# A planner with traced costs, gate and up weights in eight tensors, and expert numbers loaded elsewhere

## The chip, the cores and the metric

The kernel runs on one core of a Trainium2 chip. The metric is the device time of one execution in microseconds (us). TensorE is called PE in the profile (PEld its weight loads, PEq its sequencer), VectorE DVE, ScalarE ACT, GpSimd POOL, and SyncE, which only issues DMAs here, SP.

## What is computed

16 sequences of 512 tokens with 256 features pass through half a mixture-of-experts network, a linear attention, and half a mixture-of-experts network again. Both networks have the same weights: 16 experts of width 128, of which each token takes four out of the two best groups of four, and two shared experts that all tokens pass.

```
x = x + 0.5 * ffn(layernorm(x)); x = x + attention(layernorm(x)); x = x + 0.5 * ffn(layernorm(x))

ffn, one sequence at a time:
  scores = sigmoid(x2d @ router_weight.T); sc = scores + e_bias
  the two best groups of four experts (sum of a group's two best sc), then the four best experts in them: tidx
  tw = scores at tidx, normed to a sum of 2.5
  routed = sum over the four of tw * ((silu(x @ gate_w[e].T) * (x @ up_w[e].T)) @ down_w[e].T)
  return routed + (silu(x @ sh_gate_w.T) * (x @ sh_up_w.T)) @ sh_down_w.T

attention, each of the 16 sequences by itself:
  q, k = softplus(gelu(x @ w1.T + b1) @ w2.T + b2); v, g = gelu(x @ w.T + b)
  out = ((q k^T) v * SCALE + v) * z * g; return out @ p_w.T + p_b
```

## The kernel before

**Routings.** A network on one sequence is a "routing": 32 of them, 0 to 15 the first network, 16 to 31 the second. The last two are dense: all 16 experts are computed for all 512 tokens. The other 30 are sparse. For each token and each of its four experts, POOL's indirect DMA (`scatter`, L1480, 16 DMAs to a routing) writes the normed token, as float16 high and low halves, into a row of `xd` that belongs to that expert. 30 sparse routings are done in six stages (4, 6, 6 and 5, 5, 4 of them). When all rows of a stage are in `xd`, SP reads them back transposed (`xload`, L968) in units of 512 rows: 72 "units of four" (four experts with 128 rows each) and 72 "units of two" (two experts with 256 rows). Which experts a unit holds depends on the data: a small table `tab` has their numbers.

**A unit on PE.** `gate` and `up` are each a product with float16 high and low halves in three matmuls (`three`, L991 to 997) for each of the two halves of the 256 features, so in a unit of four each is 8 groups of three matmuls of 128 columns, in a unit of two 4 groups of 256. `down` (L1124) has two halves of two float32 matmuls each. ACT makes the silu (L1341) and takes `down` out of PSUM (L1348), DVE multiplies gate and up (L1734), SP stores the rows, POOL gathers four rows to each token (L1494, 16 DMAs to a routing), and DVE combines them (L1773). Shared experts and dense ones use 512 columns at a time (L1084, L1085, L1089; `down` at L1145, L1156).

**The expert's address.** The number of an expert is loaded from `tab` into a register of PE's sequencer by a TENSOR_LOAD (`find_experts`, L1061 to 1067). The address of a weight tile is then worked out on PE's queue, ahead of the matmul that reads it: `w_of` (L1075) picks expert `e` from a tensor that holds high (or low) halves of all 18 experts, gate and up, and both feature halves. The call for the next unit's experts stands in `up` of the unit before, ahead of its last group (`find_next`, L1069 to 1073, called in `gate_or_up`, L1078 to 1100):

```
if m and a == n - 1:
    find_next(g)
last = three(ps[:, c], [(w_of(gu_hi, e, m, k), w_of(gu_lo, e, m, k), xp[:, k], xp[:, KT + k])
                        for k in range(KT)])
```

**Weights.** At the start gate and up weights are loaded (`wload`, L907), transposed by PE (`turn_w`, L999), and split into a high half by ACT (`w_hi`) and a low half by DVE (`w_lo`, L1522), through a ring of eight staging buffers, one expert at a time.

**The order.** The order on all engines is made when the kernel is built, by `Plan` (from L117): a list of pieces (`gate` of a unit, `scatter` of a routing's quarter, `proj` of a sequence) with what each waits for (`lay_out`, L227). `put_in_order` (L440) takes again and again the piece that could begin first by the costs in `WEIGHT` and `MOVES` (L120 to 131), with ranks for ties; `could_begin` (L417) has the free time of the engine, of PSUM banks and of other buffers, and `put` (L459) adds the cost, and `landed = end + 0.25` (L475) for a semaphore to arrive. A unit of four has 0.12 more for `gate` and `up` (L471). Each engine then walks its pieces in that order, so PE and the others execute in the planner's order whatever the real durations are, and semaphores hold what must wait.

The second network's routing of a sequence begins when the attention of that sequence has ended, and the attention when the first network's sum of that sequence has been gathered and combined. So work of both networks and of attention lies side by side for most of the span, in one queue to each engine.

Of the kernel before, what the change touches and what calls it, by code (L numbers as in the profile page):

```python
# [14 lines left out]
P = 128  # L15
# [69 lines left out]

def unit_tables():
# [28 lines left out]
class Plan:  # L115
# [6 lines left out]
        PE=dict(turn_w=0.5, small=0.4, turnR=0.95, logits=0.75, rank=0.25, turn_tab=0.3, gate=1.36, up=1.36, down=0.89, dense_down=0.89,  # L122
                turnA=0.95, proj=2.65, second=3.5, gproj=1.36, kv=1.85, z=0.5, apply=1.85, regroup=0.95, out=4.4),
        ACT=dict(small_hi=0.6, w_hi=0.6, w_copy=0.6, norm=2.1, normA=2.1, xs_hi=1.05, xtf_hi=1.03, xtf_lo=1.03, sigmoid=0.9,
                 silu=0.62, yev=0.62, xta_hi=1.2, gelu=2.0, absolute=1.05, exp=2.1, ln=2.1, gate_gelu=1.9, ot=1.6),
        POOL=dict(rootR=1.7, rootA=1.7, scatter=5.1, gather=5.1),
        DVE=dict(small_lo=0.6, w_lo=0.69, group_p=0.5, stats=1.85, xs_lo=1.25, scores=0.8, groups=1.85, experts=2.3,
                 slots=1.5, weights=2.2, count_big=3.0, pick_big=2.4, count_rest=3.2, table_cols=3.6, table=0.3, prod=0.7, shared_sum=0.7, combine=3.3,
                 statsA=1.85, xta_lo=1.4, add_bias=1.4, gate_bias=0.7, finish=1.25,
                 dense_weights=1.6, dense_sum=1.1, kv_mask=0.45, mix=3.0, gate_out=1.45, residual=1.4))  # L130
    MOVES = dict(wload=0.8, load=1.6, store=1.6, zero_rows=5.5, xload=3.2, ystore=0.85, scatter=1.7, gather=1.7)
# [29 lines left out]
    def __init__(self, split, n_ffn):  # L161
# [20 lines left out]
        self.split, self.n_weights, self.n_ffn = split, len(split), n_ffn  # L182
# [44 lines left out]
    def lay_out(self):  # L227
        piece = self.piece
        for n in range(self.n_weights):
            pw = n == self.n_weights - 1  # L230
            piece("wload", n, *[("next", "wload", n - 1)] * (n > 0), *[("turn_w", n - RING_W)] * (n >= RING_W))
# [227 lines left out]
    def put(self, p, at):  # L459
# [15 lines left out]
        landed = end + 0.25  # L475
# [48 lines left out]
def macaron(nc, x, q_w1, q_b1, q_w2, q_b2, k_w1, k_b1, k_w2, k_b2, v_w, v_b, g_w, g_b, p_w, p_b,  # L524
            router_w, e_bias, gate_w, up_w, down_w, sh_gate_w, sh_up_w, sh_down_w, out):
    ctx = ExitStack()
    with ctx:
# [9 lines left out]
        groups = [("gu", E), ("gu", E + 1), ("dn", E)]  # L537
        groups += [g for e in range(0, E, 2) for g in (("gu", e), ("gu", e + 1), ("dn", e))]
        N_FFN = len(groups)
        groups += [("at", a) for a in (K1, Q1, V, G)]  # L540
        groups += [("at2", a) for a in (K2, Q2)] + [("pw", 0)]
        split = [kind in ("gu", "at") for kind, _ in groups]
        plan = Plan(split, N_FFN)
# [3 lines left out]
        gu_hi = sb("gu_hi", [P, NE, 2, KT, P], F16)  # L547
        gu_lo = sb("gu_lo", [P, NE, 2, KT, P], F16)
# [243 lines left out]
        def blocks_of(n):  # L792
            kind, i = groups[n]
            st = staging[n % RING_W]
            if kind in ("gu", "dn"):
# [5 lines left out]
        def resident(n):  # L801
            kind, i = groups[n]
            if kind == "gu":
                return [t[:, i].rearrange("p m k o -> p (m k o)") for t in (gu_hi, gu_lo)]
# [83 lines left out]

        def quarters(n, b):
# [11 lines left out]
        def _(sp):  # L901
# [5 lines left out]
            def wload(n):  # L907
                if n >= RING_W:
                    sp.wait_ge(w_turned, n - RING_W + 1)
# [80 lines left out]
        def _(pe):  # L990
# [8 lines left out]
            def turn_w(n):  # L999
                if groups[n][0] == "pw":  # L1000
                    pe.wait_ge(p_grouped, 2)
                else:
                    pe.wait_ge(w_loaded[n % RING_W], loads_of[n])
# [868 lines left out]
```

## Time and profile before

| what | value |
|---|---|
| median of 3 runs (lowest, highest) | 1797.33 us (1797.11, 1799.44) |
| the profiled execution, its own time | 1798.92 us |
| span of its trace | 1797.0 us |
| mean granted clock of PE | 0.975 of full |
| PE busy, matmuls | 92%, 12429 |
| DVE, POOL, ACT busy | 61%, 58%, 51% |
| DMA | 343.39 MB, mean 191 GB/s |

Busy time is the time in which at least one instruction of the engine runs, so matmuls that overlap are counted once. The span starts and ends with the first and last recorded instruction; the profiled execution's own time is 1.9 us longer. A row of a timeline has the start, the duration and, in brackets, the idle time before it with what ended it; "issue" stands for time in which the engine waited for nothing that the profile shows. PEldq and PEq are PE's sequencer: register operations and loads to registers stand in its rows and are not counted as busy.

### The profile page before, as it was taken

How to read it: one execution, taken by the hardware profiler on the slowest of the kernel's cores; microseconds unless marked ns; L12 is line 12 of the kernel's file. 1: busy time of each engine (PE TensorE's matmuls, PEld its weight loads, DVE VectorE, ACT ScalarE, POOL GpSimd, SP SyncE). 2: the span in 40 equal slices, each digit the busy share in tenths (PEclk: the TensorE clock that was granted, in tenths of full speed). 3: DMA queues.
4: the chain of work that ended last, by engine and by line, in shares of the span. 5: the costliest groups of instructions: out<-in, count | busy, mean ns of one | idle time of the engine just before them, and what ended most of it. 6: DMA issues, size and time to landing. Idle time of an engine off the chain costs nothing.

```text
span 1797.0 us, 39890 instructions
## 1 busy us (share of the span) xinstructions
PE 1647.4 (92%) x12429; PEld 1255.9 (70%) x12429; DVE 1094.9 (61%) x3414; ACT 912.3 (51%) x1388; POOL 1041.8 (58%) x1187
## 2 busy tenths in 40 slices
PE   5766999999999999999999999999999999898998
PEld 4434767767777777777777777777787777676565
DVE  4775465674565656657645654765655776443787
ACT  6323434434675564665656756656566656322111
POOL 3477764677736557737346446355366676733673
PEclk9978999999999999999999999999999999999999
DMA  9637988999856866869467668477577799998452
GB/s 291 226 118 178 242 246 220 238 266 227 214 130 180 197 163 179 196 148 226 109 165 203 150 169 204 105 196 189 131 199 193 191 255 214 247 208 233 149 171 80
DMA packets 502899, 343.39 MB, mean 191 GB/s; under 512 B 333592, under 2 KB 471984, under 8 KB 502704
## 3 DMA queue, kind: packets, MB, share of 16 engines
q1 hardware_dynamic: 456436, 214.92, 49.0%
q0 software_dynamic: 46080, 125.89, 25.0%
q8 instruction: 116, 1.90, 0.5%
q14 instruction: 79, 0.65, 0.1%
q10 hardware_dynamic: 188, 0.03, 0.0%
HBM read 96.37 MB, written 168.82 MB: 148 GB/s over the span
## 4 chain that ended last, share of the span: by engine, by line
PE 40%; POOL 21%; DVE 11%; issue 11%; SPq 7%; DMA 6%; ACT 3%; DVEq 0%; POOLq 0%; ACTq 0%
POOL xd L1480 10%; POOL yg L1494 9%; PE bank L1141 6%; SPq L968 5%; PE bank L994 5%; PE bank L996 4%; PE bank L995 4%; PE bank L1194 4%; PE bank L1156 3%; DMA yg<-yd,idx 3%; PE bank L1084 3%; PE bank L1085 3%; PE bank L1089 3%; DVE xb L1773 2%; PE bank L1145 2%
## 5 line engine op out<-in xcount | busy, mean ns | idle before, releaser
L1480 POOL DMA_INDIRECT xd<-xs,idx x480 | 481.6, 1003 | 452.8 <-DVE idx L1631 140.8
L1494 POOL DMA_INDIRECT yg<-yd,idx x480 | 476.3, 992 | 215.0 <-issue 151.4
L994 PE MATMUL bank<-xtp,gu_hi 128*128 128x128 f16 (+1 forms) x1728 | 372.7, 241 | 26.3 <-DMA xtp<-xd 15.5
L995 PE MATMUL bank<-xtp,gu_hi 128*128 128x128 f16 (+1 forms) x1728 | 371.4, 241 | 0.0
L996 PE MATMUL bank<-xtp,gu_lo 128*128 128x128 f16 (+1 forms) x1728 | 369.5, 240 | 0.0
L1734 DVE SCALAR_TENSOR_TENSOR h<-bank,h 128x512 f32<-128x512 f32 x240 | 165.5, 690 | 284.0 <-PE bank L996 194.2
L1141 PE MATMUL bank<-dn,h 128*128 x1152 | 310.7, 393 | 19.7 <-DVE h L1734 9.9
L1348 ACT ACTIVATE ybuf<-bank 128x512 f32<-128x512 f32 x288 | 171.4, 595 | 292.4 <-PE bank L1141 272.2
L1341 ACT ACTIVATE h<-bank 128x512 f32<-128x512 f32 x240 | 142.2, 597 | 302.3 <-PE bank L1089 160.1
L1141 PEld LDWEIGHTS bank<-dn,h 128*128 128x128 f32 x1152 | 203.3, 192 | 68.3 <-issue 41.1
L1773 DVE SCALAR_TENSOR_TENSOR xb<-yg,comb,xb 128x256 f32<-128x256 f32 x480 | 195.2, 477 | 86.3 <-DMA yg<-yd,idx 86.1
L994 PEld LDWEIGHTS bank<-xtp,gu_hi 128*128 x1728 | 171.5, 99 | 56.2 <-issue 35.8
L995 PEld LDWEIGHTS bank<-xtp,gu_hi 128*128 x1728 | 172.0, 100 | 27.7 <-issue 1.4
L996 PEld LDWEIGHTS bank<-xtp,gu_lo 128*128 x1728 | 171.6, 99 | 8.1
L1145 PE MATMUL bank<-dn,h 128*128 128x256 f32 x512 | 128.9, 396 | 28.5 <-DVE h L1734 17.5
L1084 PE MATMUL bank<-xtf,gu_hi 128*128 128x512 f16 x312 | 120.8, 387 | 12.4 <-ACT xtf L1322 7.0
L1145 PEld LDWEIGHTS bank<-dn,h 128*128 128x128 f32 x512 | 94.4, 194 | 48.5 <-DVE h L1734 22.5
L1085 PE MATMUL bank<-xtf,gu_hi 128*128 128x512 f16 x312 | 120.4, 386 | 0.0
L1194 PE MATMUL bank<-at,act 128*128 128x256 f32 x512 | 117.0, 382 | 1.8 <-DVE kqx L1777 1.8
L1194 PEld LDWEIGHTS bank<-at,act 128*128 128x128 f32 x512 | 95.5, 190 | 14.8 <-issue 2.1
L1089 PE MATMUL bank<-xtf,gu_lo 128*128 128x512 f16 x312 | 94.2, 384 | 0.4 <-issue 0.2
L1296 ACT ACTIVATE xn<-xb,shift,rstd 128x256 f32<-128x256 f32 x128 | 66.3, 591 | 44.9 <-POOL shift L1464 33.4
(238 smaller groups left out, 2768.9 us busy)
## 6 DMA issues: line engine op xcount, KB each, us to landing
yd<-ybuf SPq DMA_DIRECT2D x144, 256.0 KB
yd<-ybuf SPq DMA_DIRECT2D x288, 128.0 KB
xr<-xb SPq DMA_DIRECT2D x30, 512.0 KB
xb<-xr SPq DMA_DIRECT2D x30, 512.0 KB, 5.6
xb<-in_attn_x_dram SPq DMA_DIRECT2D x16, 512.0 KB, 4.6
out_dram<-xb SPq DMA_DIRECT2D x16, 512.0 KB
xd<-xs,idx POOLq DMA_INDIRECT x480
yg<-yd,idx POOLq DMA_INDIRECT x480
```

The costliest lines, as they stand in the source:

```text
L994: pe.matmul(out_ap, a_hi, b_hi, start=(i == 0), stop=False)
L995: pe.matmul(out_ap, a_hi, b_lo, start=False, stop=False)
L996: last = pe.matmul(out_ap, a_lo, b_hi, start=False, stop=(i == n - 1 and not more))
L1084: pe.matmul(ps[:], gu_hi[:, e, m, k], rows_t[:, 0, k], start=(k == 0), stop=False)
L1085: pe.matmul(ps[:], gu_hi[:, e, m, k], rows_t[:, 1, k], start=False, stop=False)
L1141: last = pe.matmul(dst, h[:, g % RING_H, c], w, start=True, stop=True)
L1145: last = pe.matmul(dst, h[:, (g - 1 + s) % RING_H, c], dn[:, E + s, :], start=(s == 0), stop=(s == SHARED - 1))
L1194: last = pe.matmul(dst, act32[:, i, k, t * P:(t + 1) * P], at2[:, (K2, Q2)[i], k], start=(k == 0), stop=(k == KT - 1))
L1348: act.activation(flat(ybuf[:, t % RING_Y]), down_ps[k % DOWNS][:], ACT.Copy).then_inc(yev_done, 1)
L1480: pool.indirect_dma_start(out=xd[buffer_of[q]][:, :], out_offset=bass.IndirectOffsetOnAxis(ap=idx[:, r % SEQS, t, k:k + 1], axis=0), in_=x ...
L1494: pool.indirect_dma_start(out=yg[:, half, t % 2, j].bitcast(U32), out_offset=None, in_=yd[buffer_of[q]][:, :], in_offset=bass.IndirectOffs ...
L1773: dve.scalar_tensor_tensor(out=part, in0=yg[:, half, par, j], scalar=comb[:, c % SEQS, t, j:j + 1], in1=part, op0=ALU.mult, op1=ALU.add).t ...
```

## The change

Four things are changed together.

1. The planner's costs: nearly all entries in `WEIGHT` and `MOVES`, the addition for units of four (0.12 to 0.05) and the time for a semaphore to land (0.25 to 0.35). The rule itself stays. The order on all engines is laid anew by it.
2. Routed gate and up weights lie in eight tensors (high or low, gate or up, feature half) with the expert as the first index behind the partition, instead of two. The shared experts' weights have tensors of their own.
3. `find_next` is gone. The load of a unit's experts stands behind the last PE piece ahead of its `gate` that `long_enough` accepts, but not ahead of the `gate` of the unit before.
4. The start-up loads gate and up weights for four experts as a group (`weight_groups`, `four_of`), since a tensor now holds one kind for all experts, and `turn_w` waits for the four transfers of its group.

The diff, cut; the rest of the costs change in the same manner as those shown.

```
     WEIGHT = dict(
-        PE=dict(turn_w=0.5, small=0.4, turnR=0.95, logits=0.75, rank=0.25, turn_tab=0.3, gate=1.36, up=1.36, down=0.89, dense_down=0.89,
-                turnA=0.95, proj=2.65, second=3.5, gproj=1.36, kv=1.85, z=0.5, apply=1.85, regroup=0.95, out=4.4),
+        PE=dict(turn_w=0.45, small=0.4, turnR=0.90, logits=0.62, rank=0.15, turn_tab=0.23, gate=1.31, up=1.31, down=0.87, dense_down=0.87,
+                turnA=1.04, proj=2.60, second=3.47, gproj=1.31, kv=1.79, z=0.45, apply=1.79, regroup=0.88, out=3.91),
...
         POOL=dict(rootR=1.7, rootA=1.7, scatter=5.1, gather=5.1),
...
-    MOVES = dict(wload=0.8, load=1.6, store=1.6, zero_rows=5.5, xload=3.2, ystore=0.85, scatter=1.7, gather=1.7)
+    MOVES = dict(wload=0.8, load=1.6, store=1.6, zero_rows=5.5, xload=3.4, ystore=0.85, scatter=1.87, gather=1.87)
...
-            weight += 0.12 if unit[0] == "pair" and self.is_quad(unit[1]) else 0.0
+            weight += 0.05 if unit[0] == "pair" and self.is_quad(unit[1]) else 0.0
...
-        landed = end + 0.25
+        landed = end + 0.35
...
-            piece("turn_w", n, ("wload", n), *[("turn_w", n - 1)] * (n > 0), *[("group_p", n)] * pw)
+            piece("turn_w", n, ("wload", four_of(self.groups, n)[-1]), *[("turn_w", n - 1)] * (n > 0), *[("group_p", n)] * pw)
...
-        groups += [g for e in range(0, E, 2) for g in (("gu", e), ("gu", e + 1), ("dn", e))]
+    for e in range(0, E, 4):
+        groups += [("gu", e + j) for j in range(4)] + [("dn", e), ("dn", e + 2)]
...
-        gu_hi = sb("gu_hi", [P, NE, 2, KT, P], F16)
-        gu_lo = sb("gu_lo", [P, NE, 2, KT, P], F16)
+        gu = [[[sb(f"gu_{hl}{m}{k}", [P, E, P], F16) for k in range(KT)] for m in range(2)] for hl in range(2)]
+        gu_shared = [sb(f"gu_shared_{hl}", [P, SHARED, 2, KT, P], F16) for hl in range(2)]
...
+        def long_enough(step):
+            name, key = step
+            if name in ("gate", "up"):
+                kind, i = plan.units[key][:2]
+                return kind != "pair" or not plan.is_quad(i)
+            return name in ("down", "dense_down", "proj", "second", "gproj", "kv", "apply", "out", "turnR")
...
-            def find_next(g):
-                kind, i = plan.units[g + 1][:2] if g + 1 < len(plan.units) else (None, None)
-                if kind == "pair" and 2 * i != stage[plan.stage_of_tile(2 * i)]["tile"]:
-                    find_experts(i)
-            def w_of(tensor, e, m, k):
-                return tensor[:, bass.ds(e, 1), m, k].rearrange("p e o -> p (e o)")
+            pe_steps = [step for step in plan.steps if plan.engine[step[0]] == "PE"]
+            found_after = {}
+            for p in range(1, plan.pairs):
+                if 2 * p != stage[plan.stage_of_tile(2 * p)]["tile"]:
+                    at = pe_steps.index(("gate", unit_of_pair[p])) - 1
+                    while not long_enough(pe_steps[at]) and pe_steps[at] != ("gate", unit_of_pair[p - 1]):
+                        at -= 1
+                    found_after.setdefault(pe_steps[at], []).append(p)
+            def then_find(name, piece):
+                def with_finds(key):
+                    piece(key)
+                    for p in found_after.get((name, key), ()):
+                        find_experts(p)
+                return with_finds
+            def w_of(hl, e, m, k):
+                return gu[hl][m][k][:, bass.ds(e, 1)].rearrange("p e o -> p (e o)")
```

In the program as built, PE's fused address operations (printed as ISA) fall from 2160 to 864: of the 1728 of `gate` and `up` 432 are left, one for each expert of a unit, and the 432 of `down` stay. Single register operations rise from 1728 to 3024. The number of matmuls stays.

PE's queue before, at the end of `up` of a unit of four, around the load of the next unit's experts (the one at 605 us of the trace; `xtp` are the unit's rows, `gu_hi` and `gu_lo` the weights, `tab` the table of experts):

```order
L994 ISA
L994 MATMUL bank<-xtp,gu_hi 128x128
L995 MATMUL bank<-xtp,gu_hi 128x128
L996 REGISTER_ALU
L996 MATMUL bank<-xtp,gu_lo 128x128
L1065 TENSOR_LOAD tab
L994 ISA
L994 MATMUL bank<-xtp,gu_hi 128x128
L995 MATMUL bank<-xtp,gu_hi 128x128
L996 REGISTER_ALU
```

PE's queue of the change at a load before a unit of four (L1093 is the load, L1021 to L1023 are `three`, L1178 is `down`, `dn` its weights):

```order
L1178 ISA
L1178 MATMUL bank<-dn,h 128x256
L1178 ISA
L1178 MATMUL bank<-dn,h 128x256
L1093 TENSOR_LOAD tab
L1021 ISA
L1021 MATMUL bank<-xtp,gu 128x128
L1022 MATMUL bank<-xtp,gu 128x128
L1023 REGISTER_ALU
L1023 MATMUL bank<-xtp,gu 128x128
L1021 REGISTER_ALU
L1021 MATMUL bank<-xtp,gu 128x128
```

The load has moved from between two groups of one unit to behind a `down` half, and the second group's address is an addition. Over the whole program, the instruction ahead of a load was, before, a matmul of 128 columns in a unit of four 53 times, of 256 columns in a unit of two 58 times, of 512 columns 28 times, and something else 5 times. It is now a routed `down` 44 times, a shared one 19 times, L1023 at 256 columns 25 times, L1128 at 512 columns 24 times, a `turnR` transposition 12 times, L1023 at 512 columns 5 times, at 128 columns 4 times, and other attention or routing work 11 times.

POOL's queue before, around the gathers of the first sums (L1480 scatters rows of routings of the next stage, L1494 gathers rows of the first stage for the sum of a sequence, 16 DMAs to a sequence; the four rows between are the layernorm of the attention that follows):

```order
L1480 DMA xd<-xs,idx 51200x512 x8
L1494 DMA yg<-yd,idx 128x256 x16
L1480 DMA xd<-xs,idx 51200x512 x4
L1494 DMA yg<-yd,idx 128x256 x8
L1456 TENSOR_TENSOR veps<-mv,ln_eps 128x4
L1457 TENSOR_TENSOR minus_mean<-mv,minus_one 128x4
L1461 TENSOR_TENSOR rstd<-veps,minus_half 128x4
L1464 TENSOR_TENSOR shift<-minus_mean,rstd 128x4
L1494 DMA yg<-yd,idx 128x256 x8
L1480 DMA xd<-xs,idx 51200x512 x4
L1494 DMA yg<-yd,idx 128x256 x4
```

The same stretch of POOL's queue in the change, where L1518 is the scatter and L1532 the gather:

```order
L1518 DMA xd<-xs,idx 51200x512 x16
L1532 DMA yg<-yd,idx 128x256 x16
L1518 DMA xd<-xs,idx 51200x512 x12
L1532 DMA yg<-yd,idx 128x256 x8
L1494 TENSOR_TENSOR veps<-mv,ln_eps 128x4
L1495 TENSOR_TENSOR minus_mean<-mv,minus_one 128x4
L1499 TENSOR_TENSOR rstd<-veps,minus_half 128x4
L1502 TENSOR_TENSOR shift<-minus_mean,rstd 128x4
L1532 DMA yg<-yd,idx 128x256 x8
L1518 DMA xd<-xs,idx 51200x512 x8
L1532 DMA yg<-yd,idx 128x256 x12
```

More scatters stand ahead of and between the first gathers. Counted from the program's start, the scatter DMAs ahead of the first, second, third and fourth sum's first gather were 196, 200, 204 and 256, and are 212, 224, 232 and 240; for the fifth and sixth sum they are 288 both before and now.

## Rows read from the trace of the kernel before

**Rows 1.** Page, busy time, share of the span and instructions of each engine.

```profile
PE 1647.4 (92%) x12429; PEld 1255.9 (70%) x12429; DVE 1094.9 (61%) x3414; ACT 912.3 (51%) x1388; POOL 1041.8 (58%) x1187
```

**Rows 2.** Windows: length, busy PE PEld DVE ACT POOL, PE's clock, DMA share, GB/s.

```profile
0.00:180.00 180.00, 117.76 (x789) 77.48 (x790) 117.57 (x487) 69.72 (x119) 104.45 (x154) 0.89 0.67 203
180.00:1620.00 1440.00, 1361.59 (x10760) 1068.77 (x10757) 854.45 (x2650) 812.85 (x1220) 843.56 (x938) 0.99 0.78 194
1620.00:1797.00 177.00, 168.06 (x884) 109.69 (x884) 122.89 (x277) 29.75 (x50) 93.83 (x96) 0.98 0.54 158
```

**Rows 3.** Page, the chain that ended last, shares by engine.

```profile
PE 40%; POOL 21%; DVE 11%; issue 11%; SPq 7%; DMA 6%; ACT 3%; DVEq 0%; POOLq 0%; ACTq 0%
```

**Rows 4.** Waits: engine and line, what ended them, us in total, times, longest.

```profile
POOL xd L1480 <- DVE idx L1631: 140.8, 13, 25.3
...
DVE xb L1773 <- DMA yg<-yd,idx: 86.1, 27, 8.5
...
PE bank L994 <- issue: 8.9, 21, 0.8
```

**Rows 5.** Line L1065: count, ns min/median/max, first and last start.

```profile
L1065 PEldq TENSOR_LOAD <-tab x144: 327/541/1725, 158.2 to 1650.1; - x144
```

**Rows 6.** PE's timeline in two units of four, 602.7 to 606.

```profile
602.77 0.22 PE L994 MATMUL bank<-xtp,gu_hi 128*128 128x128 f16 x1
602.82 0.22 PE L995 MATMUL bank<-xtp,gu_hi 128*128 128x128 f16 x1
...
602.93 0.22 PE L994 MATMUL bank<-xtp,gu_hi 128*128 128x128 f16 x1
...
603.67 0.23 PE L994 MATMUL bank<-xtp,gu_hi 128*128 128x128 f16 x1 [0.40 <-DVE h L1734]
...
603.90 0.23 PE L994 MATMUL bank<-xtp,gu_hi 128*128 128x128 f16 x1
...
604.14 0.23 PE L994 MATMUL bank<-xtp,gu_hi 128*128 128x128 f16 x1
...
605.06 0.22 PE L996 MATMUL bank<-xtp,gu_lo 128*128 128x128 f16 x1
605.78 0.23 PE L994 MATMUL bank<-xtp,gu_hi 128*128 128x128 f16 x1 [0.50 <-issue]
```

**Rows 7.** PE's timeline, a `down` half and the `gate` of a unit of two.

```profile
609.87 1.03 PE L1141 MATMUL bank<-dn,h 128*128 x4
610.73 0.27 PE L994 MATMUL bank<-xtp,gu_hi 128*128 128x256 f16 x1
610.84 0.27 PE L995 MATMUL bank<-xtp,gu_hi 128*128 128x256 f16 x1
...
611.06 0.27 PE L994 MATMUL bank<-xtp,gu_hi 128*128 128x256 f16 x1
```

**Rows 8.** PE's lines by form: busy us, mean ns, idle before, releasers.

```profile
L994 PE MATMUL bank<-xtp,gu_hi 128*128 128x128 f16 x1152 | 212.1, 222 | 13.0 <-issue 7.1 <-DMA xtp<-xd 5.0 <-DVE h L1734 0.4
...
L994 PE MATMUL bank<-xtp,gu_hi 128*128 128x256 f16 x576 | 160.7, 279 | 13.2 <-DMA xtp<-xd 10.4 <-issue 1.9 <-DVE h L1734 0.9
```

**Rows 9.** Register operations on PE's queue at L994 and L996.

```profile
L994 PEldq FUSED_REGOPS  x1728: 46/46/46, 161.9 to 1657.5; - x192
...
L996 PEldq ALU_OP  x1728: 32/32/42, 162.0 to 1657.6; - x192
```

**Rows 10.** Timeline of PE's weight loads in the stretch of rows 6.

```profile
603.68 0.10 PEld L995 LDWEIGHTS bank<-xtp,gu_hi 128*128 x1
603.75 0.10 PEld L996 LDWEIGHTS bank<-xtp,gu_lo 128*128 x1
603.90 0.10 PEld L994 LDWEIGHTS bank<-xtp,gu_hi 128*128 x1
```

**Rows 11.** Page, POOL's scatters: busy us, mean ns, idle before.

```profile
L1480 POOL DMA_INDIRECT xd<-xs,idx x480 | 481.6, 1003 | 452.8 <-DVE idx L1631 140.8
```

**Rows 12.** Line L1522, the low halves of gate and up weights.

```profile
L1522 DVE SCALAR_TENSOR_TENSOR gu_lo<-bank,gu_hi x18: 678/690/693, 13.4 to 48.8; 128x512 f16<-128x512 f32 x18
```

More of the change, by code:

```diff
@@ L83, in stages, with weight_groups, four_of @@
     return out
+def weight_groups():
+    groups = [("gu", E), ("gu", E + 1), ("dn", E)]
+    for e in range(0, E, 4):
+        groups += [("gu", e + j) for j in range(4)] + [("dn", e), ("dn", e + 2)]
+    n_ffn = len(groups)
+    groups += [("at", a) for a in (K1, Q1, V, G)]
+    groups += [("at2", a) for a in (K2, Q2)] + [("pw", 0)]
+    return groups, n_ffn
+def four_of(groups, n):
+    kind, i = groups[n]
+    return range(n - i % 4, n - i % 4 + 4) if kind == "gu" and i < E else range(n, n + 1)
 def unit_tables():
@@ L126 @@
+        ACT=dict(small_hi=0.6, w_hi=0.50, w_copy=0.50, norm=1.98, normA=1.98, xs_hi=0.95, xtf_hi=0.91, xtf_lo=0.91, sigmoid=0.30,
+                 silu=0.50, yev=0.50, xta_hi=1.10, gelu=2.0, absolute=0.95, exp=1.95, ln=1.95, gate_gelu=1.9, ot=1.56),
         POOL=dict(rootR=1.7, rootA=1.7, scatter=5.1, gather=5.1),
[L127 to L130, printed above, removed]
@@ L131 @@
-    MOVES = dict(wload=0.8, load=1.6, store=1.6, zero_rows=5.5, xload=3.2, ystore=0.85, scatter=1.7, gather=1.7)
+        DVE=dict(small_lo=0.6, w_lo=0.60, group_p=0.5, stats=1.85, xs_lo=1.14, scores=0.80, groups=1.83, experts=2.27,
+                 slots=1.38, weights=2.20, count_big=3.0, pick_big=2.4, count_rest=3.2, table_cols=1.40, table=0.3, prod=0.61, shared_sum=0.61, combine=3.17,
+                 statsA=1.85, xta_lo=1.21, add_bias=1.21, gate_bias=0.61, finish=1.25,
+                 dense_weights=1.6, dense_sum=0.79, kv_mask=0.34, mix=3.03, gate_out=1.34, residual=1.32))
@@ L181, in __init__ @@
         assert len(self.tables) == self.pairs
-        self.split, self.n_weights, self.n_ffn = split, len(split), n_ffn
+        self.groups, self.n_ffn = weight_groups()
+        self.split, self.n_weights = [kind in ("gu", "at") for kind, _ in self.groups], len(self.groups)
         self.lay_out()
@@ L794, in blocks_of @@
             st = staging[n % RING_W]
+            if kind == "gu" and i < E:
+                return [staging[j % RING_W][:, (i % 4) * P:(i % 4 + 1) * P] for j in four_of(groups, n)]
             if kind in ("gu", "dn"):
@@ L1002, in turn_w @@
                 else:
[L1003 removed]
+                    for j in four_of(groups, n):
+                        pe.wait_ge(w_loaded[j % RING_W], loads_of[j])
                 side_is_free(pe, "turn_w", n)
@@ L1261, in _ @@
             pe.wait_ge(consts_ready, CONSTS)
-            plan.walk(dict(turn_w=turn_w, small=small, turnR=turnR, logits=logits, rank=rank, turn_tab=turn_tab,
-                           gate=gate_, up=up, down=down, dense_down=dense_down, turnA=turnA, proj=proj, second=second_, gproj=gproj,
-                           kv=kv_, z=z, apply=apply, regroup=regroup, out=out_))
+            pieces = dict(turn_w=turn_w, small=small, turnR=turnR, logits=logits, rank=rank, turn_tab=turn_tab,
+                          gate=gate_, up=up, down=down, dense_down=dense_down, turnA=turnA, proj=proj, second=second_, gproj=gproj,
+                          kv=kv_, z=z, apply=apply, regroup=regroup, out=out_)
+            plan.walk({name: then_find(name, piece) for name, piece in pieces.items()})
         @block.scalar
```

40 lines of the change are left out of this document (18 added, 22 removed).

## The prediction

> **What bounds the kernel now.** I read the whole first, then stages, the chain, the waits, then TensorE piece by piece. The busy row [rows 1] puts PE at 92% of 1797.0 us; the next engine, DVE, at 61%. The windows [rows 2] split this: PE idles 180 − 117.76 = 62.2 us in the first 180 us, 78.4 in the next 1440, 8.9 in the last 177. So after start-up PE idles 87.3 us, at a granted clock of 0.99 and 0.98 (2.4 GHz): that is the room for a better order alone. The chain that ended last [rows 3] says how much of shorter PE work reaches the end: PE 40% and issue 11%, against POOL 21%, DVE 11%, SP's queue 7%, DMA 6%. In the waits [rows 4], POOL's scatters wait for the routing's `idx` (140.8 us, 13 times), and DVE's combine for gathered rows (86.1 us, 27 times). So PE sets the end in long stretches, and between them a loop of routing, scatter, expert work, gather and attention does.
>
> **Part (a), the expert-number loads.** There are 144 on PE's queue: median 541 ns, shortest 327, longest 1725 [rows 5]. By the printed order 58 stand in `up` of a unit of two, 53 in `up` of a unit of four, 28 in 512-column work, 5 elsewhere; 138 of them move (six are a stage's first). Behind one in a unit of four PE runs dry: the matmul at 605.06 is the last, the next begins at 605.78, and 0.50 us of that is idle put to issue [rows 6]. Plain spacing there is 0.055 (602.77 to 602.82), so this load costs 0.72 − 0.055 = 0.665: the idle of 0.50 and 0.165 more that the last matmul's drain hides. The waits have 8.9 us of it in 21 gaps [rows 4], so all of it is 8.9 + 21 x 0.165 = **12.4 us**.
>
> In the new order 44 loads stand behind a routed `down`, 19 behind a shared one, most others behind 256 or 512 columns; four are left behind 128x128 matmuls. The two matmuls of a `down` half keep PE at work for 0.86 us (609.87 to 610.73 [rows 7]): more than the median load, less than the longest. What remains I scale from long units as they are: 1.9 us of issue at 256 columns [rows 8] over 58 loads makes 4.5 us for 138. Ends: 0 if all are covered; 12.4 x 138/53 = 32 us, a loss of 20, if each shows as in units of four. The nearest rows are those of long units: 12.4 − 4.5, so **−8 us of PE time**. SP's queue carries none of these loads.
>
> **Part (b), the registers.** Of 1728 fused address operations at L994, 46 ns each, 432 stay and 1296 become one addition, 32 ns as at L996 [rows 9]; matmuls and weight loads stay equal in number. Where the queue runs ahead, groups of three 128-column matmuls start 0.166 us apart (602.77, 602.93) and this costs nothing. Where it does not, they start 0.235 apart (603.67, 603.90, 604.14) [rows 6]. PE's weight loads show why: the next comes 0.07 us behind an addition, 0.15 behind a fused operation (603.68, 603.75, 603.90) [rows 10]. How many groups are so paced comes from L994 at 128x128 [rows 8]: each row lasts 0.222 us, so a group adds 0.166 to the 212.1 us of busy time if the next overlaps it, and 0.222 if not; 212.1 = 0.166 x 1152 + 0.056 x n gives n = 373. Less 144 that are the last of a `gate` or `up` (72 units of four) and 21 ahead of gaps, some 208 are paced, and lose 208 x (0.235 − 0.166) = 14.4 us. Three quarters of the fused operations go, so at most 10.8 us come back; if only the 14 ns between the two durations do, 208 x 0.75 x 0.014 = 2.2 us. Between them, nearer the middle because the weight loads favour the upper: **−6 us**. Groups of 256 columns need 3 x 0.11 = 0.33 us (610.73 to 611.06 [rows 7]) and are not paced: nothing.
>
> The Trainium skill, "TensorE: Matmul & The Clock Gate", section "Wait — 56ns, not 53.3ns?", speaks against this part: with hardware decode off a MATMUL takes the sequencer some 62 ns. By it a group would take 3 x 62 + 46 + 32 = 264 ns before and 250 after, still paced, and the part would be worth 2 us. This trace disagrees: matmuls start 55 ns apart, and paced groups 235.
>
> **What of PE's 14 us reaches the end.** The chain runs over PE and issue for 51% of the span [rows 3]. The other half of the saving turns into longer waits on POOL or DVE. Half of 14 is **−7 us**, ends 0 and −14.
>
> **Part (c), the new order.** Nearly every cost in the planner's table falls to a traced length (PE `gate` 1.36 to 1.31, `out` 4.4 to 3.91), the semaphore's landing grows from 0.25 to 0.35, and all engines walk another order. POOL's own costs are left (1.7, 5.1). The room is 87.3 us of idle PE [rows 2], but the same rule places the pieces, POOL's transfers last as long as before (1003 ns each for 480 scatters [rows 11]), and the loop's waits of 140.8 and 86.1 us stay unless routing comes earlier. No row prices an order. Its ends are −87 and, if a sum slips, the +28 of the rival below; I choose **−8 us**, under a tenth of the room, as the first stages' wait for rows can shrink but not go.
>
> **Parts at nothing.** Gate and up weights now come four experts at a time, and a transposition waits for four transfers. Their last low halves are made by about 49.5 us (L1522, 18 times, from 13.4 to 48.8 [rows 12]) and the first routed load is issued at 158.2 [rows 5]: over 100 us of cover. Were it gone, a wait for three more weight groups would show once at the start, at one group per (48.8 − 13.4) / 17 = 2.1 us some 6 us. Eight tensors hold the same bytes.
>
> **Sum.** −7 − 8 = −15 on the profiled execution, 1798.92 to 1783.9. That one is 1.6 us over the median of 1797.33, so the median becomes **1782 us**. A measurement here can tell 0.2%, 3.6 us, from no change. The forecast's own range is 1773 to 1791: a quarter to three quarters of PE's 14 (3.5 to 10.5) and 2.5 to 13.5 from the order, together 6 to 24 us.
>
> **Rivals.** First, *PE binds throughout*: all 14 us reach the end, and the order gives twice my choice, 16 us. 1797.3 − 30 = 1767. For it: PE at 92%, 0.99 clock, 1361.59 of 1440 us busy [rows 2]. Against: half of the chain is not PE.
>
> Second, *nothing passes*: the loop over POOL, DVE and DMA (21 + 11 + 6 + 7%) [rows 3] sets each stage's end, PE's savings become waits for scattered rows, and the order is worth nothing: 1797. For it: DVE's 86.1 us for gathered rows. Against: 40% of the chain on PE, and PE's idle after 180 us is only 5%.
>
> Third, *slower: scatters stand ahead of gathers*. On POOL the first sum's gathers now stand behind 212 scatters instead of 196, the second's behind 224 instead of 200, the third's behind 232 instead of 204; the fourth's behind 240 instead of 256. At 1.003 us each [rows 11] the first three sums can begin 16 to 28 us later, and with them the first attentions, on which second-half routings wait. If the delay of 28 is not made up, the time is 1797 + 28 − 14 = 1811. It decides where the fourth sum's gathers also begin later than before, for all that they have 16 fewer scatters ahead. For it: POOL is 21% of the chain, and waits for scatter inputs are its largest. Against: POOL idles 42% of the span [rows 1], and PE has routed and shared work to fill that time.
>
> That the change does not do what it says is excluded by the printed order: loads, additions and scatters stand where told.
>
> **How the numbers follow.** Forecast 0.52, first rival 0.20, second 0.13, third 0.15. The range 1765 to 1802 holds forecast, first and second rival, and a small part of the third (a delay of which two thirds are made up). Forecast and first rival are faster by over 0.2%: 0.72. The second is within 0.2%: 0.13. The third is slower: 0.15.
>
> **What would show it.** (a): the 21 issue gaps ahead of L994's successor fall to a few, under 5 us. (b): paced groups in units of four fall from 0.235 to under 0.2 us apart. (c): PE's idle after 180 us falls below 80 us. The share passed on: the span falls by more or less than half of PE's busy and issue time saved. The third rival: the first gathers start later, and DVE's wait for gathered rows grows past 100 us. The prediction is wrong in mechanism if the gaps stay and the time falls, or the gaps go and it does not.

## The result and the profile after

The change is slower: median 1803.95 us of 20 runs (1795.13 to 1810.69) against 1794.75 for the kernel before on the same chips, ratio 1.0047, 95% interval 1.0033 to 1.0062. Forecast was 1782 with a range of 1765 to 1802 and 0.15 for slower, so the change went the other way and ended above the range. The profiled execution took 1800.43 us, 1.5 us longer than that of before, so it shows less of the loss than the medians do; where a reading rests on the difference, a second trace of the change (1809.68 us) is named beside it.

The page after (busy row and chain), to set against [rows 1, 3]:

```profile
PE 1639.0 (91%) x12429; PEld 1250.1 (70%) x12429; DVE 1098.3 (61%) x3414; ACT 898.7 (50%) x1380; POOL 1052.9 (59%) x1187
...
PE 38%; POOL 28%; issue 12%; DVE 9%; DMA 5%; SPq 4%; ACT 3%; POOLq 0%; DVEq 0%; ACTq 0%
```

PE is busy 8.4 us less, though not all of that can be put to the edits: the second trace of the change has 1642.4 us, and e2 below, which has neither of PE's savings, 1638.7. In the chain PE and issue have kept their share (51% before, 50% now), and POOL's has grown from 21% to 28%. The windows after, columns as in [rows 2]:

```profile
0.00:180.00 180.00, 122.60 (x840) 82.79 (x841) 123.35 (x506) 72.46 (x122) 107.66 (x157) 0.87 0.69 211
180.00:1620.00 1440.00, 1356.24 (x10755) 1065.43 (x10753) 857.01 (x2644) 798.65 (x1213) 853.36 (x939) 0.99 0.79 194
1620.00:1798.00 178.00, 160.21 (x839) 101.90 (x837) 117.90 (x264) 27.54 (x47) 91.90 (x93) 1.00 0.52 148
```

After start-up PE idles 83.8 + 17.8 = 101.6 us; before it was 87.3. Over the whole span PE is 8.4 us less busy and 9.9 us more idle (159.5 against 149.6): what PE saved has turned into idle PE, and 1.5 us more. Waits after, against [rows 4]:

```profile
POOL xd L1518 <- DVE idx L1669: 237.3, 11, 28.3
...
DVE xb L1811 <- DMA yg<-yd,idx: 76.5, 27, 8.6
...
PE bank L1178 <- ACT ybuf L1386: 26.5, 17, 7.5
...
PE bank L1021 <- issue: 1.9, 7, 0.6
```

The issue gaps ahead of gate and up fell from 8.9 to 1.9 us, as the loads' move should make them. The 237.3 us of waits for `idx`, 140.8 before, overstate the growth, as a wait goes to whichever line ended last: before, another 140.3 us stood under the neighbouring L1634. All of POOL's idle time ahead of scatters grew from 452.8 to 468.1 us. New at the top of PE's own list is the wait for ACT to take `down` out of PSUM: 26.5 us, where it was 6.4.

One such wait can be followed to its root, in the trace of the change from 412 to 428 us. DVE, POOL, ACT and PE in turn:

```profile
412.06 0.38 DVE L1579 BATCH_NORM_AGGREGATE mv<-bn 128x2 f32<-128x6 f32 x4
...
421.85 1.15 POOL L1532 DMA_INDIRECT yg<-yd,idx  x1 [0.30 <-issue]
423.02 0.22 POOL L1494 TENSOR_TENSOR veps<-mv,ln_eps 128x4 f32<-128x4 f32 x1
...
424.95 2.07 ACT L1334 ACTIVATE kqx<-xb,shift,rstd 128x256 f32<-128x256 f32 x4 [6.64 <-POOL shift L1502]
426.93 0.57 ACT L1386 ACTIVATE ybuf<-bank 128x512 f32<-128x512 f32 x1
...
427.75 2.07 PE L1178 MATMUL bank<-dn,h 128*128 x4 [7.47 <-ACT ybuf L1386]
```

The windows around it, columns as above:

```profile
420.00:430.00 10.00, 2.53 (x7) 1.79 (x7) 5.03 (x20) 2.70 (x6) 8.01 (x11) 0.50 1.11 296
430.00:440.00 10.00, 10.00 (x90) 8.19 (x89) 4.53 (x17) 6.61 (x9) 7.72 (x8) 0.87 0.77 202
```

The first attention's variance is ready at about 412.4 us. POOL's four small operations on it stand behind scatters and gathers in its queue (the two order excerpts of POOL ahead of the prediction show this very place: 16, 16, 12 and 8 DMAs, where it was 8, 16, 4 and 8) and begin at 423.02. ACT's norm waits, the eviction behind the norm on ACT's queue waits, and PE idles 7.47 us. PE's granted clock is 0.50 (1.2 GHz) in the ten microseconds of that gap and 0.87 in the next ten, so work after the gap also runs slower: a `down` half took 1.03 us at 412.47 and takes 2.07 here. Before, the same operation waited 4.2 us:

```profile
404.40 0.38 DVE L1541 BATCH_NORM_AGGREGATE mv<-bn 128x2 f32<-128x6 f32 x4
...
408.96 0.22 POOL L1456 TENSOR_TENSOR veps<-mv,ln_eps 128x4 f32<-128x4 f32 x1
```

The second trace of the change has the same gap, 8.10 us at 428.39. It is one hole; what follows shows that it is not the whole loss.

### The profile page after: what moved, and what is told of

Its sections match the earlier page's. It is cut to its first block, busy times and chain, and to the rows that moved or that the text cites. A ratio compares the mean times of both kernels' runs of the same rounds, so it can differ in the third digit from the quotient of the medians.

```text
span 1798.5 us, 39912 instructions
## 1 busy us (share of the span) xinstructions
PE 1639.0 (91%) x12429; PEld 1250.1 (70%) x12429; DVE 1098.3 (61%) x3414; ACT 898.7 (50%) x1380; POOL 1052.9 (59%) x1187
## 4 chain that ended last, share of the span: by engine, by line
PE 38%; POOL 28%; issue 12%; DVE 9%; DMA 5%; SPq 4%; ACT 3%; POOLq 0%; DVEq 0%; ACTq 0%
POOL yg L1532 15%; POOL xd L1518 12%; PE bank L1178 7%; PE bank L1021 5%; PE bank L1023 5%; PE bank L1022 4%; PE bank L1231 3%; PE bank L1182 3%; DVE xb L1811 2%; DMA yg<-yd,idx 2%; SPq L995 2%; PE bank L1125 2%; PE bank L1126 2%; PE bank L1128 2%; DVE h L1772 1%
## 5 line engine op out<-in xcount | busy, mean ns | idle before, releaser
L1518 POOL DMA_INDIRECT xd<-xs,idx x480 | 493.5, 1028 | 468.1 <-DVE idx L1669 237.3
L1532 POOL DMA_INDIRECT yg<-yd,idx x480 | 476.2, 992 | 180.8 <-issue 143.1
L1021 PE MATMUL bank<-xtp,gu 128*128 128x128 f16 (+1 forms) x1728 | 368.1, 239 | 10.1 <-DMA xtp<-xd 4.4
L1022 PE MATMUL bank<-xtp,gu 128*128 128x128 f16 (+1 forms) x1728 | 367.9, 239 | 0.0
L1023 PE MATMUL bank<-xtp,gu 128*128 128x128 f16 (+1 forms) x1728 | 367.0, 239 | 0.0
L1178 PE MATMUL bank<-dn,h 128*128 x1152 | 308.7, 391 | 40.1 <-ACT ybuf L1386 26.5
L1178 PEld LDWEIGHTS bank<-dn,h 128*128 128x128 f32 x1152 | 202.8, 191 | 92.0 <-issue 65.2
L1811 DVE SCALAR_TENSOR_TENSOR xb<-yg,comb,xb 128x256 f32<-128x256 f32 x480 | 195.3, 479 | 76.5 <-DMA yg<-yd,idx 76.5
L1021 PEld LDWEIGHTS bank<-xtp,gu 128*128 x1728 | 169.8, 98 | 35.7 <-issue 19.0
L1022 PEld LDWEIGHTS bank<-xtp,gu 128*128 x1728 | 170.0, 98 | 23.2 <-issue 0.5
L1023 PEld LDWEIGHTS bank<-xtp,gu 128*128 x1728 | 169.8, 98 | 8.1 <-issue 0.2
L1182 PE MATMUL bank<-dn,h 128*128 128x256 f32 x512 | 130.6, 400 | 25.7 <-DVE h L1772 13.2
L1125 PE MATMUL bank<-xtf,gu_shared 128*128 128x512 f16 x248 | 98.1, 395 | 10.3 <-ACT xtf L1360 7.0
L1126 PE MATMUL bank<-xtf,gu_shared 128*128 128x512 f16 x248 | 98.3, 396 | 0.0
L1193 PE MATMUL bank<-dn,h 128*128 128x256 f32 x256 | 66.9, 385 | 11.7 <-DVE h L1772 11.7
```

Of the source, the lines that this page charges most:

```text
L1021: pe.matmul(out_ap, a_hi, b_hi, start=(i == 0), stop=False)
L1022: pe.matmul(out_ap, a_hi, b_lo, start=False, stop=False)
L1023: last = pe.matmul(out_ap, a_lo, b_hi, start=False, stop=(i == n - 1 and not more))
L1178: last = pe.matmul(dst, h[:, g % RING_H, c], w, start=True, stop=True)
L1182: last = pe.matmul(dst, h[:, (g - 1 + s) % RING_H, c], dn[:, E + s, :], start=(s == 0), stop=(s == SHARED - 1))
L1518: pool.indirect_dma_start(out=xd[buffer_of[q]][:, :], out_offset=bass.IndirectOffsetOnAxis(ap=idx[:, r % SEQS, t, k:k + 1], axis=0), in_=x ...
```

## The experiments

All ratios are against the kernel before on the same chip, with 95% intervals, five rounds each. The chips differ (medians of before from 1793.68 to 1798.11 us on those of e1 to e18), so a few us between traces of two chips mean nothing.

| run | order of the pieces | loads, registers | start-up | ratio |
|---|---|---|---|---|
| the change | its own | new | by four | 1.0047 (1.0033 to 1.0062) |
| e18, the change again | its own | new | by four | 1.0039 (1.0024 to 1.0054) |
| e1 | of before | new | by four | 1.0062 (1.0029 to 1.0094) |
| e2 | new costs | of before | single | 1.0021 (1.0000 to 1.0041) |
| e3 | the change, 0.12 | new | by four | 1.0037 (1.0019 to 1.0055) |
| e4 | old costs | new | by four | 1.0037 (1.0017 to 1.0058) |
| e5 | of before | loads new | single | 1.0021 (0.9998 to 1.0043) |
| e6 | old costs | of before | by four | 1.0053 (1.0026 to 1.0080) |
| e7 | the change | loads new | by four | 1.0074 (1.0049 to 1.0099) |
| e8 | the change | registers new | by four | 1.0068 (1.0042 to 1.0094) |
| e9 | that of e6 | of before | single | 1.0050 (1.0023 to 1.0076) |
| e10 | e4's start, then of before | new | by four | 0.9988 (0.9966 to 1.0010) |
| e11 | old costs, 0.26 | of before | single | 1.0252 (1.0222 to 1.0282) |
| e12 | three entries mended | new | by four | 0.9960 (0.9937 to 0.9982) |
| e13 | the change, 0.34 | new | by four | 1.0180 (1.0145 to 1.0214) |
| e14 | the change, 0.36 | new | by four | 1.0100 (1.0067 to 1.0133) |
| e15 | mended, 0.34 | new | by four | 1.0024 (1.0003 to 1.0045) |
| e16 | mended, 0.36 | new | by four | 1.0079 (1.0047 to 1.0112) |
| e17 | the change | of before | by four | 1.0058 (1.0029 to 1.0086) |

### Which part is slow: e1 to e4

e1 lays the order of before by a script: the planner takes the pieces in a given sequence, and the rest of the kernel is the change.

```
-            p = best[2]
-            self.open.remove(p)
-            self.put(p, self.could_begin(p))
+            script.pop(at)
+            self.open.remove(p)
+            self.put(p, begin)
```

> The change with the order of before laid piece by piece on every engine (only the start-up's high and low copies of weights keep the new grouping); expert-number loads, eight tensors and register additions are those of the change. Theory S (the loss is in the new order, which puts 3 to 8 more units of expert work ahead of the attention's last product of each sequence on PE's queue): nothing of the loss is here, and PE's shorter work shows alone: 4 to 10 us faster than the kernel before, so 0.994 to 0.998 of it. Theory R (the loss is in the loads' new place, the registers or the start-up by four experts): as slow as the change, 1.003 to 1.006. Theory L (nothing of PE's saving passes, the rest is chance): 0.998 to 1.002.

Measured 1.0062: theory S fell here, or so it seemed. But the trace has the first scatter at 72.4 us, before at 64.4, and its own time, 1802.44 us, is 8.8 over the median of before on that chip: a loss as large as the late start. PE's start-up order of before does not suit weights that come four experts at a time, so this run alone does not tell S from R; e10 below does.

e2 is the old kernel with the new costs, e3 and e4 the change with costs put back:

```
-            weight += 0.05 if unit[0] == "pair" and self.is_quad(unit[1]) else 0.0
+            weight += 0.12 if unit[0] == "pair" and self.is_quad(unit[1]) else 0.0
```

> The kernel before with the change's table of costs, transfer times, 0.05 and 0.35, and nothing else. By the printed order its attention's last products of sequences 10 to 15 have 151, 159, 168, 177, 185, 193 units ahead on PE, before 148, 155, 163, 171, 181, 191. Theory S: PE's 8 us are not saved and 2 to 6 units of some 4 us stand ahead, so 8 to 18 us slower than before, ratio 1.004 to 1.010. Theory R: the same as before, 0.998 to 1.002. Theory L: anything within 1 percent either way.

> The change with one number put back: 0.12 instead of 0.05 for gate and up of a unit of four. By the printed order the last products of sequences 10 to 15 then have 145, 152, 160, 169, 179, 187 units ahead, fewer than before (148 to 191) and than the change (153 to 194). Theory S: attention comes early again, 8 to 20 us faster than the kernel before, ratio 0.989 to 0.996. Theory R: as slow as the change, 1.003 to 1.006. Theory L: no tie to these counts, anything within 1 percent.

> The change with all of the old costs (table, transfers, 0.12 and 0.25). The order is not that of before, since the start-up by four experts shifts it: 150, 157, 165, 173, 184, 194 units ahead of the last products of sequences 10 to 15, two to three more than before. Theory S: some 8 us lost to these units against PE's saving of 4 to 10, so within 0.4 percent of the kernel before, 0.997 to 1.003, and between the first run of this series and the change. Theory R: 1.003 to 1.006. Theory L: anything within 1 percent.

e2 was barely slower (its interval begins at 1.0000), and e3, in which attention comes earliest of all, was about as slow as the change: theory S in its simple form (units ahead of the attention decide) is wrong.

### Loads, registers and start-up one by one: e5 to e8, e17, e18

e5 puts only `find_experts` where the change has it; e6 takes only the start-up by four (an evicted group is written to `gu[hl][:, i - i % 4:i - i % 4 + 4, m, k]`); e7 and e8 undo one part of the change each, e17 both.

```
-                return gu[hl][m][k][:, bass.ds(e, 1)].rearrange("p e o -> p (e o)")
+                return gu[hl][:, bass.ds(e, 1), m, k].rearrange("p e o -> p (e o)")
...
+                    if m and a == n - 1:
+                        find_next(g)
```

> The kernel before, its own order on every engine, its start-up, its two tensors and fused addresses; only the expert-number loads stand where the change puts them (behind the last long piece ahead of the unit's gate). Theory A (the loads' new place costs time): slower than before by 0.3 to 0.6 percent. Theory B (the start-up with groups of four experts costs it): faster, 0.996 to 0.999, since some 5 to 8 us of PE's dry stretches go and about half reaches the end. Theory C (the register additions or the eight tensors cost it): as in B.

> The kernel before with gate and up weights loaded in groups of four experts alone: old costs, expert-number loads inside up as before, two tensors and fused addresses; the planner lays its order anew by the old costs, as in the run with all of the old costs. Theory B (start-up): slower than before by 0.3 to 0.6 percent, and as slow as the run with all of the old costs (1.0037). Theory A or C: this kernel has neither, so 0.998 to 1.002, by which the run with all of the old costs would be 0.2 to 0.5 percent slower than it.

> The change with its order, its places of the loads and its start-up, but the routed gate and up weights in two tensors, so that all 1728 fused address operations are back. Theory C (eight tensors or additions cost time): 0.3 to 0.5 percent faster than the change, 0.999 to 1.002 of the kernel before. Theory A or B: as slow as the change, or slower by up to 6 us where the fused operations pace PE: 1.004 to 1.008.

> The change with its order, registers and start-up, but the expert-number loads back inside up of the unit before, ahead of its last group. Theory A (the loads' new place costs time): 0.3 to 0.5 percent faster than the change, 0.999 to 1.002 of the kernel before. Theory B or C: as slow as the change or slower by up to 6 us, 1.004 to 1.008, since PE runs dry behind the loads again.

> The change with its order and start-up, but the loads back inside up and the weights in two tensors, so both of PE's savings are undone at once. If half of PE's saving of some 13 us reaches the end, as forecast, it is 5 to 9 us slower than the change on the same chip, 1.007 to 1.011 of the kernel before. If all of it reaches the end, 11 to 15 us slower. If nothing does, the same as the change within 2 us.

> The change itself, unaltered, on the same chip as the run with both undone, so that the two can be compared: 1.003 to 1.006 of the kernel before, as measured.

e6 alone is slower by 0.53%: the part that the prediction had costed at nothing. e7 and e8 are no faster than the change, so neither the registers nor the loads' place harms. e17 is 0.19% slower than e18 on its chip (medians 1809.58 and 1805.79): both savings together are worth some 3 to 4 us in the change's order, where 5 to 9 were expected, with intervals wide enough for 0 and for 9. In e5, alone, the loads' move shows neither theory A's loss nor theory B's gain. Its trace shows a rest of what they cost, at the new place, a load behind a `down` half (PE, 762 us):

```profile
762.73 1.13 PE L1156 MATMUL bank<-dn,h 128*128 x4
764.68 0.28 PE L1002 MATMUL bank<-xtp,gu_hi 128*128 128x256 f16 x1 [0.83 <-issue]
```

That load took 1.54 us, and PE was idle for 0.83 us ahead of the next matmul: the 0.86 us of a `down` half [rows 7] cover the median load and not this one.

### The order or the start-up's own work: e9, e10

e9 has everything of before, start-up included, and only the sequence of pieces of e6, by the same script. e10 has the change's parts, up to the first routed gate the sequence of e4, from there on that of before:

```
+        first = begun.steps.index(("gate", begun.unit_of_pair[0]))
...
+        prefix = begun.steps[:first]
+        script = prefix + [p for p in script if p not in set(prefix)]
```

> The kernel before, with its start-up by single experts, its loads and its addresses, but with the order of the run of the start-up alone laid piece by piece on every engine. Theory O (the sequence of pieces after the start-up costs the time, not the start-up's own work): as slow as that run, 1.003 to 1.008 of the kernel before. Theory P (waiting for weights of four experts costs it): as fast as before, 0.998 to 1.002.

> Start-up by four experts, loads and register additions of the change; up to the first routed gate the order is that of the run with all of the old costs (whose first scatter began at 56.3 us, before 64.4), from there on the order of before piece by piece on every engine. Theory O: faster than the kernel before by the earlier start (up to 8 us) and by half of PE's 8 to 12 us that loads and registers give: 0.991 to 0.998. Theory P: slower, 1.003 to 1.007, as all kernels so far with this start-up.

e9 is as slow as e6, so the sequence costs it, and not the work of the start-up: regrouping the weights in the planner made the greedy rule choose otherwise for the rest of the program. e10, with the same start-up and the sequence of before behind it, is level with before, and it has all parts of the change but its order. The sequence is what separates slow from not slow; theory P is out. e1 and e10 differ only in the pieces ahead of the first routed gate, and are 0.74% apart (1.0062 and 0.9988): so e1's loss was its start. e10 misses theory O's range as well: what it should have gained by an earlier first scatter (59.3 us in its trace) and by PE's savings did not come, as its interval ends at 0.34% faster.

### Truer costs or chance: e11 to e16

```
e11   landed = end + 0.25   ->  landed = end + 0.26
e12   pick_big=2.4, count_rest=3.2, table_cols=1.40   ->  pick_big=1.7, count_rest=3.6, table_cols=2.6
e13, e14   the change, landed 0.34 and 0.36;   e15, e16   e12, landed 0.34 and 0.36
```

> The kernel before with the semaphore's landing at 0.26 instead of 0.25 in the planner and nothing else: a change without meaning in itself, but the order changes from early on (units ahead of the last products of sequences 4 and 10: 107 and 154, before 99 and 148). Theory O (orders of this rule differ by chance, and the one of before is among the good ones): 1.001 to 1.008. Theory P: 0.998 to 1.002. If costs nearer to the chip make better orders, this tiny step changes nothing: 0.998 to 1.002.

> The change with the three entries of its table that stand furthest from the traced lengths mended: table_cols 1.40 to 2.6, pick_big 2.4 to 1.7, count_rest 3.2 to 3.6. Theory O: another draw, no tie to how true the costs are: 1.001 to 1.008. Theory T (the change is slower because its table has wrong entries, and truer costs make better orders): 0.994 to 1.000.

> The change with the semaphore's landing at 0.34 instead of 0.35 in the planner, nothing else. Theory O (orders of this rule differ by chance by up to 2 percent, at whatever costs): anywhere in 0.99 to 1.03, not tied to the change's 1.005. Theory T (the wrong entries of the table make bad orders, so every order around them is bad): 1.002 to 1.010.

> The change with the semaphore's landing at 0.36 instead of 0.35, nothing else. Theory O: anywhere in 0.99 to 1.03. Theory T: 1.002 to 1.010.

> The change with the three mended entries (table_cols 2.6, pick_big 1.7, count_rest 3.6), landing at 0.34 instead of 0.35. Theory O: anywhere in 0.99 to 1.03, above 1.0 as likely as below. Theory T (truer costs make better orders): 0.993 to 0.999, as the mended run at 0.35 (0.996).

> The change with the three mended entries, landing at 0.36 instead of 0.35. Theory O: anywhere in 0.99 to 1.03, above 1.0 as likely as below. Theory T: 0.993 to 0.999.

A step of 0.01 us in one cost made the old kernel 2.5% slower, more than theory O had allowed, and the change 0.5 to 1.3% slower than it was (1.0100 and 1.0180 of before). The mended table gave the only kernel clearly faster than before, e12, and two steps beside it gave slower ones: theory T fails at its neighbours. Two of the three mended entries, `pick_big` and `count_rest`, stand the same in the table of before, so they alone cannot be why the change is slower. Mended costs came out lower on average (0.9960, 1.0024, 1.0079 against 1.0047, 1.0180, 1.0100), but three draws each, with a spread as large as the difference, do not settle whether truer costs help.

What a bad sequence does is seen in e11's windows and in when the last attention's output product starts. The row of L1255 (L1292 in the change, L1711 in e9) has first and last start of that product; before, the change, e9, e11 (with its window of 180 to 1620 us), e12, e3:

```profile
L1255 PE MATMUL bank<-pw,soft x256: 379/379/454, 482.6 to 1545.5; 128*128 128x256 f32 x128
```

```profile
L1292 PE MATMUL bank<-pw,soft x256: 378/380/483, 500.4 to 1564.9; 128*128 128x256 f32 x128
```

```profile
L1711 PE MATMUL bank<-pw,soft x256: 379/379/634, 500.6 to 1579.3; 128*128 128x256 f32 x128
```

```profile
L1255 PE MATMUL bank<-pw,soft x256: 379/379/454, 487.6 to 1618.2; 128*128 128x256 f32 x128
```

```profile
180.00:1620.00 1440.00, 1330.30 (x10354) 1035.61 (x10353) 840.55 (x2594) 785.16 (x1185) 836.87 (x925) 0.97 0.77 188
```

```profile
L1292 PE MATMUL bank<-pw,soft x256: 379/379/435, 493.7 to 1557.4; 128*128 128x256 f32 x128
```

```profile
L1292 PE MATMUL bank<-pw,soft x256: 379/379/435, 494.5 to 1526.5; 128*128 128x256 f32 x128
```

In e11 PE is busy 31 us less between 180 and 1620 us than before, at a clock of 0.97 where it was 0.99, and the last attention is 73 us late; its span is 1839.7. The change's is 19 us late, e9's 34. So a chain of sixteen attentions that falls behind may be one way to lose. But e3's is 19 us early, and e3 is 0.37% slower than before; e12's is 12 us late, and e12 is the fastest. Neither this nor the count of units ahead of each attention, by which e1 to e4 were forecast, orders the kernels by time.

The scatters of the change end late too; all routings, start of the first and of the last (before, then the change):

```profile
L1480 POOL DMA_INDIRECT xd<-xs,idx x480: 956/967/1960, 64.4 to 1443.1; - x160
```

```profile
L1518 POOL DMA_INDIRECT xd<-xs,idx x480: 956/965/3066, 60.3 to 1478.9; - x160
```

The change begins 4.1 us earlier and ends scattering 35.8 us later; e12, faster than before, ends 25.7 us later (1468.8). The change's fifth stage's expert work ended at 1462 us, before the sixth stage's rows were there; in 1460 to 1480 us PE was busy 11.77 of 20 us:

```profile
1460.00:1480.00 20.00, 11.77 (x77) 9.36 (x76) 18.22 (x58) 6.17 (x11) 15.59 (x15) 0.91 0.52 178
```

## Why the prediction was wrong, step by step

**The order, −8 us: this step failed.** It was a number by choice, with no row behind it but the room of 87.3 us. With both savings undone (e17) the change's order and start-up are 0.58% slower than before, some 10 us; e9 shows that the sequence suffices for a loss of that size. The argument that "the same rule places the pieces" took the rule for a smooth function of its costs. It is not: 0.01 us moves the end by 0.5 to 2.5%. With its order taken back to that of before behind the start-up (e10), the rest of the change is level with before. So in place of −8 us the order cost some 9 to 11 us, by e17 and by the change and e18 against e10, each give or take some 5. Of ten other sequences that ran as the planner laid them (e2, e3, e6, e11 to e16, the change), eight came out slower than before, e2 with an interval that touches 1 and e12 faster, though most of these kernels also had PE's savings. The term's ends, −87 and +28, left room for that; the choice between them had nothing behind it. The order's sign failed as well: PE's idle after 180 us was to fall below 80 us, and is 101.6.

**Parts at nothing: the cover held, the conclusion failed.** The last low halves of gate and up weights came by 66.8 us (below), still 88 us ahead of the first routed load at 155.1. But the start-up by four moves pieces in the planner, and e6 and e9 put 0.5% on that. The row of the low halves after:

```profile
L1560 DVE SCALAR_TENSOR_TENSOR gu<-bank,gu x16: 680/687/693, 21.1 to 66.1; 128x512 f16<-128x512 f32 x16
```

**(a), the loads, −8 us of PE time: the mechanism and the size were right.** Issue ahead of gate and up fell by 7.0 us (8.9 to 1.9), and with what drains hide, the gaps that end with a load, counted over both traces, fell from 14.4 us in 31 to 3.6 us in 11, where 4.5 was forecast to stay. In one order, that of the change, the waits with both savings undone (e17) and with both (e18) say the same:

```profile
PE bank L1026 <- issue: 10.5, 20, 1.1
```

```profile
PE bank L1021 <- issue: 2.7, 7, 0.8
```

The longest in the trace of the change is 0.55 us behind a `down`:

```profile
1555.98 1.13 PE L1178 MATMUL bank<-dn,h 128*128 x4
1557.66 0.28 PE L1021 MATMUL bank<-xtp,gu 128*128 128x256 f16 x1 [0.55 <-issue]
```

**(b), the registers, −6 us: mis-sized.** The operations went as told (1296 additions at L1021, 32 ns each), but a paced group still takes 0.225 us, not under 0.2:

```profile
684.42 0.22 PE L1021 MATMUL bank<-xtp,gu 128*128 128x128 f16 x1
...
684.64 0.22 PE L1021 MATMUL bank<-xtp,gu 128*128 128x128 f16 x1
...
684.87 0.22 PE L1021 MATMUL bank<-xtp,gu 128*128 128x128 f16 x1
```

0.236 to 0.225 is 11 ns, near the 14 ns between the two durations and far from the 0.07 to 0.08 that the gaps between weight loads had suggested. The number of paced groups was too high as well: the prediction worked out 208, losing 14.4 us, and a count over the trace of before (128-column groups with neither idle time nor a load between them that start at least 0.19 us apart) finds 100, losing 7.9 us beyond 0.166 each. In the change it finds 146, losing 10.0. The same count in the change's order, over e17, e8, e7 and e18, shows why: 10.0 us lost with neither saving, 7.7 with the additions alone, 14.7 with the loads' new place alone, 10.3 with both. So the additions were worth 2 to 4 us, and the loads' new place, which takes the lead from the first groups of a `gate`, took that back; the prediction had no term for it.

The prediction set against this part an estimate from a figure of the Trainium skill ("TensorE: Matmul & The Clock Gate", section "Wait — 56ns, not 53.3ns?"), some 62 ns of the sequencer per matmul with hardware decode off: a group would fall from 264 to 250 ns and stay paced, a gain of 2 us. The trace disagrees with these lengths, 236 and 225, and agrees that groups stay paced; which decode was in use, no run here shows.

**Half of PE's saving reaches the end, −7 us: not shown, and too large.** Between the traces of e17 and e18, in one order, PE's issue gaps ahead of gate and up fall by 7.8 us and its busy time by 2.4 (1644.7 to 1642.4): some 10 us, not 14, since (b) came to nothing on balance. At the end 3.4 us (0.19%) came of it, not told from zero with certainty; e5 and e10, in the order of before, gained nothing that could be told. By the prediction's own last sign, gaps that go while the time does not fall, its mechanism was wrong for the change as a whole: what the shorter gaps gave was less than what the order took.

**The third rival** came out on its side, slower, but not by its clause. The scatters ahead of the first gathers did much of what it said (the first three sums' gathers begin 2.7, 14.4 and 21.0 us later, where 16 to 28 were forecast, the first attention's product starts 17.8 us later, 500.4 against 482.6, and the 7.47 us hole at 420 us is theirs). But the fourth sum did not begin later (481.4 us against 543.5), DVE's wait for gathered rows fell from 86.1 to 76.5 us instead of passing 100, and by the third attention the lag was 6 us. It grew again at 1120 to 1285 us, and there it did in e12 too, which is faster than before.

## What to carry to other kernels

Where a greedy planner lays the whole order, every edit to a cost, a dependence or an early piece is a new draw of the order, and its effect is not that of the edit. Lay the old order by a script to price an edit, and price an order by running it and its neighbours: here a step of 0.01 us was worth up to 2.5%, some 45 us, where the edits saved some 10 us on PE. The mended table of e12 beats both kernels (0.9960), and it is to be kept as a sequence that was timed, not as a set of better costs.

## What was not expected of the hardware

PE's clock makes a gap dearer than it is long: the `down` half behind the gap at 420 us took twice its time, and in 180 to 1620 us the mean granted clock was 0.99 before and in the change, and 0.97 in e11, with PE idle for 110 us there instead of 78. And an operation of PE's queue that is 14 ns shorter by its own row gave 11 ns per group, although the weight load behind the longer one came 80 ns later: that delay was not the operation's price. What sets it was not tested.

It stays open why one sequence is better than another: late attention, rows that come after their stage's predecessor has ended, and small operations behind a queue of DMAs were each seen, and none of them is shown to order the kernels. What the runs show is that the sequence decides.
